# Three dense maps at the end of a graph network: another order for their pieces, result blocks and row norms

## The chip, the cores and the metric

The kernel runs on one core of a Trainium2 chip. The metric is the device time of one execution in microseconds (us). The core's engines work on their own instruction streams, each in order, and meet only at semaphores: TensorE (PE) for matrix products, VectorE (DVE) and ScalarE (ACT) for work by element, GpSimd (POOL) for index work early in this kernel, and SyncE (SP), whose queue issues most of the transfers.

## The reference

A graph network for 3125 nodes with 256 features each. Two parts, each behind a layer norm and a relu and each added to x. The first is three rounds of weighted sums over edges and two linear maps with batch norms. The second is what the change is about:

```python
e = relu(ea @ ee_w1 + ee_b1) @ ee_w2 + ee_b2
agg = segment_sum(x[src] + e, dst)            # over 53125 edges and one loop for each node
h = (1.0 + eps) * x + agg                     # 3125 x 256
h = relu(ln(h @ w1 + b1, g1, be1))            # 256 -> 1024: first map
h = relu(ln(h @ w2 + b2, g2, be2))            # 1024 -> 1024: second map
y = h @ w3 + b3                               # 1024 -> 256: third map
out = relu(ln(x + y, bn_g, bn_b))
```

`ln` is a norm over the features of a node, here over 1024 of them (256 at the end). All is float32.

## The kernel before

The edges' weights and counts are scattered into dense matrices in memory, and the aggregations are matrix products that stream these matrices through a ring of buffers. The last of them (`add_counts`, L1512) adds the counts times the features into eight PSUM banks, twice; DVE adds the banks to `S_T` (`add_sources`, L919), which is h above, transposed: features on partitions, nodes along the free axis.

The three last maps work on `S_T` in seven pieces of nodes, `MP`: four of 512 columns, two of 384 and one of 310. `MB[p]` lists the blocks of 128 nodes of piece p: four, four, four, four, three, three, three. `KH` is 8, `NM` is 7, and `CB` is 5. For a piece, each map of 1024 features makes eight outputs of 128 features, one after the other:

- PE multiplies into `bank[n_ % CB]`, n_ counting all outputs of the first and second maps in order (`first_map`, L1549: two products of 128 for an output; `second_map`, L1561: eight). Each float32 product is two matmul records in the trace. Before it writes a bank, PE waits on `m_sq` until ACT has taken the feature that was five outputs earlier.
- ACT copies the bank with its bias into `za` (first map) or `zb` (second), and its square into `sq`, a ring of two (`take_features`, L1196 and L1201).
- DVE adds the squares up in `acc` (`add_squares`, L945 and L948). The weights and biases are centred beforehand, so the mean of squares is the variance.
- PE sums `acc` over the partitions with a matrix of 1/1024 into bank 5 (`mean_squares`, L1572), ACT takes its square root (`row_deviation`, L1209), DVE its reciprocal, and multiplies the eight features with it (`scale_rows`, L956 and L959); ACT applies gain, bias and relu (`apply_rows`, L1217). Only then can the next map use a feature: in a second map's first output each product waits for its own feature on `m_re1`.

The third map makes one block of 128 nodes at a time from `zb` into bank 6 or 7 (`third_map`, L1582: eight products of 256 columns), DVE takes it (`take_result`, L966) and adds the residual, normalises and stores it into `y` (`finish_result`, L973 to L987); ACT makes the residual's row and the square root for it (`result_deviation`, L1225 and L1228). SP stores each finished block (L432).

The order on each engine is written out by hand. In PE's, behind the first map of piece 0 and its mean:

```python
for p in range(NM + 1):
    if p < NM:
        second_map(p)
    if p + 1 < NM:
        first_map(p + 1)
    if p < NM:
        mean_squares(1, p)
    if p:
        for b in MB[p - 1][:2]:
            third_map(b, p - 1)
    if p + 1 < NM:
        mean_squares(0, p + 1)
    if p:
        for b in MB[p - 1][2:]:
            third_map(b, p - 1)
```

So a second map is eight outputs without anything between them, and behind it stand the next piece's first map, the two means and the third map of the piece before. `za` is one buffer, `zb` two. On DVE the finishing of a result block stands between the sums of the second map's features, one piece later still.

Of the kernel before, what the change touches and what calls it, by code (L numbers as in the profile page):

```python
# [92 lines left out]
CB = 5  # L93


def build(nc, t, out):
    with ExitStack() as ctx:
# [64 lines left out]
        rstd = [put("rstd0", [P, 512], ht_at + 55296), put("rstd1", [P, 512], h_at)]  # L162
        sq = put("sq", [P, 2, 512], h_at + 2048)
        acc = [put(f"acc{i}", [P, 512], h_at + 6144 + 2048 * i) for i in range(2)]

# [59 lines left out]
        h1t = put("h1t", [P, 4, D], hg_at)  # L225
        t1t = put("t1t", [P, 2, D], hg_at + 4096)

        relT = own("relT", [P, GT, NGR])
# [266 lines left out]
        def _(dve):  # L495
# [440 lines left out]
            def add_squares(s, p, oc):  # L936
                w = MP[p][1]
                if oc == 0:
                    return
                dve.wait_ge(S["m_sq"], 16 * p + 8 * s + oc + 1)  # L940
                n_ = 7 * (2 * p + s) + oc - 1
                if oc == 1:
                    if p:
                        dve.wait_ge(S[("m_stat1", "m_stat2")[s]], p)
                    dve.tensor_tensor(acc[s][:, 0:w], sq[:, 0, 0:w], sq[:, 1, 0:w], ALU.add).then_inc(S["m_acc"], 1)  # L945
                else:
                    dve.wait_ge(S["m_acc"], n_)
                    dve.tensor_tensor(acc[s][:, 0:w], acc[s][:, 0:w], sq[:, oc % 2, 0:w], ALU.add  # L948
                                      ).then_inc(S["m_acc"], 1)

            def scale_rows(s, p):
                w = MP[p][1]
                z = za if s == 0 else zb[p % 2]
# [36 lines left out]
            for oc in range(KH):  # L990
                add_squares(0, 0, oc)
            for p in range(NM + 2):
                if p < NM:
                    scale_rows(0, p)
                if 2 <= p:
                    for b in MB[p - 2][2:]:
                        take_result(b)
                if 1 <= p <= NM:
                    scale_rows(1, p - 1)
                for oc in range(KH):  # L1000
                    if p < NM:
                        add_squares(1, p, oc)
                    if oc % 2 and 2 <= p and oc // 2 < len(MB[p - 2]):
                        finish_result(MB[p - 2][oc // 2])
# [3 lines left out]
                if 1 <= p <= NM:  # L1008
                    for b in MB[p - 1][:2]:
                        take_result(b)  # L1010


        @block.scalar
        def _(act):
# [176 lines left out]
            def take_features(s, p, oc):  # L1191
                n_ = 16 * p + 8 * s + oc
                w = MP[p][1]
                z = za if s == 0 else zb[p % 2]
                act.wait_ge(S["m_ch"], n_ + 1)
                act.activation(z[:, oc, 0:w], bank[n_ % CB][:, 0:w], ACT.Identity, bias=mb[:, s, oc:oc + 1])  # L1196
                if oc >= 2:
                    act.wait_ge(S["m_acc"], 7 * (2 * p + s) + oc - 1)
                elif p or s:
                    act.wait_ge(S["m_acc"], 7 * (2 * p + s))  # L1200
                act.activation(sq[:, oc % 2, 0:w], bank[n_ % CB][:, 0:w], ACT.Square, bias=mb[:, s, oc:oc + 1]  # L1201
                               ).then_inc(S["m_sq"], 1)
# [8 lines left out]

            def apply_rows(s, p):
                w = MP[p][1]
                z = za if s == 0 else zb[p % 2]
                for oc in range(KH):
# [13 lines left out]

            act.wait_ge(S["c_ev"], OUTS)  # L1230
            act.wait_ge(S["b_cen"], 2)
            for oc in range(KH):
                take_features(0, 0, oc)
            row_deviation(0, 0)
            for p in range(NM + 2):
                if p < NM:
                    apply_rows(0, p)
                if 1 <= p <= NM:
                    apply_rows(1, p - 1)
                for oc in range(KH):  # L1240
                    if p < NM:
                        take_features(1, p, oc)
                    if oc % 2 and 2 <= p and oc // 2 < len(MB[p - 2]):
                        result_deviation(MB[p - 2][oc // 2])
                if p + 1 < NM:
                    for oc in range(KH):
                        take_features(0, p + 1, oc)
                if p < NM:
                    row_deviation(1, p)
                if p + 1 < NM:  # L1250
                    row_deviation(0, p + 1)


        @block.tensor
        def _(pe):
# [282 lines left out]

            pe.wait_ge(S["w_cen"], DH + 2 * KH)
            pe.wait_ge(S["c_ev"], OUTS)  # L1540

            def first_map(p):
                c0, w = MP[p]
                for oc in range(KH):
                    n_ = 16 * p + oc
                    if n_ >= CB:
                        pe.wait_ge(S["m_sq"], n_ - CB + 1)
                    for kk in range(DH):
                        ins = pe.matmul(bank[n_ % CB][:, 0:w], w1[:, kk, oc * P:oc * P + P], S_T[:, kk, c0:c0 + w],  # L1549
                                        start=kk == 0, stop=kk == DH - 1)  # L1550
                    ins.then_inc(S["m_ch"], 1)

            def second_map(p):
                w = MP[p][1]
                for oc in range(KH):
                    n_ = 16 * p + 8 + oc
                    pe.wait_ge(S["m_sq"], n_ - CB + 1)
                    for kk in range(KH):
                        if oc == 0:
                            pe.wait_ge(S["m_re1"], KH * p + kk + 1)  # L1560
                        ins = pe.matmul(bank[n_ % CB][:, 0:w], w2[:, kk, oc * P:oc * P + P], za[:, kk, 0:w],  # L1561
                                        start=kk == 0, stop=kk == KH - 1)
                    ins.then_inc(S["m_ch"], 1)

            def mean_squares(s, p):
                w = MP[p][1]
                pe.wait_ge(S["m_acc"], 7 * (2 * p + s) + 7)
                if s:
                    pe.wait_ge(S["m_sd1"], p + 1)
                elif p:  # L1570
                    pe.wait_ge(S["m_sd2"], p)
                pe.matmul(bank[5][:, 0:w], meanm[:, :], acc[s][:, 0:w], start=True, stop=True  # L1572
# [12 lines left out]

            first_map(0)
            mean_squares(0, 0)
            pe.wait_ge(S["w3_in"], 16)
            for p in range(NM + 1):
                if p < NM:  # L1590
                    second_map(p)
                if p + 1 < NM:
                    first_map(p + 1)
                if p < NM:
                    mean_squares(1, p)
                if p:
                    for b in MB[p - 1][:2]:
                        third_map(b, p - 1)
                if p + 1 < NM:
                    mean_squares(0, p + 1)  # L1600
                if p:
                    for b in MB[p - 1][2:]:
                        third_map(b, p - 1)

# [25 lines left out]
```

## Time and profile before

| | |
|---|---|
| Median of 3 runs | 2168.49 us (2166.54 to 2172.27) |
| Profiled execution, its own time | 2165.95 us |
| Span of that execution | 2164.2 us |
| Mean granted clock of PE | 0.975 |
| PE busy | 2023.1 us (93%), 7007 matmuls |
| DVE busy | 822.0 us (38%) |
| ACT busy | 564.8 us (26%) |
| The three last maps | from 1596.05 us of the span to its end |

The profile is one execution of the program, recorded by the chip. Its times are us from the start of the span. An engine is busy while an instruction of it runs; matmuls are pipelined and their ends are modelled, so a matmul's start is firmer than its end. The granted clock is 1.00 at 2.4 GHz and 0.50 at 1.2 GHz.

### The profile page before, as it was taken

Reading aid. Unit: us, or ns where it says so; the run is one execution under the profiler, and the core shown is the slowest. Engines: PE = TensorE matmul, PEld = TensorE weight load, DVE = VectorE, ACT = ScalarE, POOL = GpSimd, SP = SyncE. Lnnn points to the kernel's source line nnn. Section 1 sums busy time; section 2 is a strip of 40 time slices with the busy share of each in tenths; the row PEclk is TensorE's granted clock in tenths of the full one; section 3 lists DMA queues with packets and bytes.
Section 4 is the critical chain, followed back from the end, with each engine's and each line's share of the span. In section 5 each row is a group of like instructions: output and inputs, shape, how many; then the busy total and the mean of one; then the engine's idle time right before and its main releaser. Section 6 shows DMA issues by size and latency. Waiting matters only on the chain.

```text
span 2164.2 us, 20266 instructions
## 1 busy us (share of the span) xinstructions
PE 2023.1 (93%) x7007; PEld 1169.1 (54%) x7007; DVE 822.0 (38%) x1570; ACT 564.8 (26%) x1039; POOL 818.5 (38%) x844
## 2 busy tenths in 40 slices
PE   6688999989999999999999999989989899999994
PEld 2366666644544544455544455458964354556673
DVE  8857777785011320000220000265430424535554
ACT  0164454410000240000330000442022533535451
POOL 0277777777777777777773000000000000000000
PEclk8899999999999999999999999989999999999998
DMA  8036668884454224444225444058820000000000
GB/s 268 11 115 214 211 232 301 311 327 155 150 149 149 89 61 149 152 153 156 74 74 146 149 152 150 0 198 277 316 76 0 0 0 8 5 8 10 8 9 14
DMA packets 108728, 271.90 MB, mean 126 GB/s; under 512 B 45775, under 2 KB 72990, under 8 KB 103251
## 3 DMA queue, kind: packets, MB, share of 16 engines
q1 hardware_dynamic: 67778, 189.79, 27.2%
q10 hardware_dynamic: 14224, 80.33, 9.8%
q0 software_dynamic: 26624, 0.48, 0.9%
q8 instruction: 58, 0.95, 0.2%
q14 instruction: 44, 0.35, 0.1%
HBM read 186.81 MB, written 83.70 MB: 125 GB/s over the span
## 4 chain that ended last, share of the span: by engine, by line
PE 90%; DVE 4%; issue 2%; ACT 2%; DMA 2%; SPq 0%; ACTq 0%; DVEq 0%
PE bank L1473 37%; PE bank L1561 16%; PE bank L1512 6%; PE bank L1441 6%; PE bank L1364 5%; PE bank L1350 4%; PE bank L1549 4%; PE bank L1582 4%; PE bank L1346 2%; PE bank L1271 2%; PE bank L1336 1%; PE bank L1312 1%; PE bank L1421 1%; DMA chunk<-in_edge_attr 1%; DMA ring<-C_d 1%
## 5 line engine op out<-in xcount | busy, mean ns | idle before, releaser
L1473 PE MATMUL bank<-ring,h_nm 128*128 128x512 f32 (+2 forms) x2100 | 798.7, 539 | 3.5 <-PE bank L1473 1.5
L1473 PEld LDWEIGHTS bank<-ring,h_nm 128*128 128x128 f32 x2100 | 394.7, 190 | 372.5 <-issue 199.4
L460 POOL DMA_INDIRECT A_d<-wS,idxA x416 | 417.7, 1004 | 214.6 <-issue 124.7
L460 POOL DMA_INDIRECT C_d<-cnt,idxC x416 | 398.3, 958 | 126.9 <-issue 126.5
L1561 PE MATMUL bank<-za,w 128*128 128x512 f32 (+2 forms) x896 | 341.2, 543 | 12.2 <-ACT za L1217 12.2
L1561 PEld LDWEIGHTS bank<-za,w 128*128 128x128 f32 x896 | 171.3, 192 | 180.1 <-issue 133.1
L646 DVE SCALAR_TENSOR_TENSOR emb<-bank,emb 128x512 fp32r<-128x512 f32 x208 | 133.9, 685 | 79.6 <-ACT emb L1078 58.4
L778 DVE BATCH_NORM_STATS2 bst<-HT 128x6 f32<-128x512 f32 (+2 forms) x42 | 26.3, 626 | 329.0 <-ACT HT L1118 329.0
L1155 ACT COPY PT<-bank 128x512 f32<-128x512 f32 (+2 forms) x28 | 14.9, 531 | 509.6 <-PE bank L1473 509.6
L1364 PE MATMUL bank<-emb,hot 128*128 128x512 f32 x416 | 124.9, 422 | 23.9 <-issue 23.1
L1078 ACT ACTIVATE emb<-bank 128x512 fp32r<-128x512 f32 x208 | 113.1, 596 | 108.2 <-PE bank L1350 108.2
L1512 PE MATMUL bank<-ring,h1hi 128*128 128x398 f32 (+1 forms) x350 | 131.4, 376 | 3.3 <-DMA ring<-C_d 2.9
L948 DVE TENSOR_TENSOR acc<-acc,sq 128x512 f32<-128x512 f32 (+2 forms) x84 | 52.4, 624 | 206.3 <-ACT sq L1201 206.1
L1512 PE MATMUL bank<-ring,h1lo 128*128 128x398 f32 (+1 forms) x350 | 128.6, 367 | 0.0
L1350 PE MATMUL bank<-ee,aT 64*128 64x256 f32 x832 | 110.5, 385 | 0.0
L827 DVE COPY h_nm<-bank 128x256 f32<-128x256 f32 (+1 forms) x50 | 21.1, 424 | 229.6 <-PE bank L1421 229.4
L1364 PEld LDWEIGHTS bank<-emb,hot 128*128 128x128 f32 x416 | 70.6, 189 | 69.0 <-issue 43.2
L1582 PE MATMUL bank<-w,zb 128*128 128x256 f32 (+1 forms) x400 | 91.2, 387 | 10.7 <-DVE y L966 6.9
L1582 PEld LDWEIGHTS bank<-w,zb 128*128 128x128 f32 (+1 forms) x400 | 75.1, 190 | 28.1 <-issue 8.5
L1350 PEld LDWEIGHTS bank<-ee,aT 64*128 64x128 f32 x832 | 81.9, 192 | 10.0
L1549 PE MATMUL bank<-S_T,w 128*128 128x512 f32 (+2 forms) x224 | 85.1, 538 | 1.6 <-DVE S_T L919 1.6
L1196 ACT ACTIVATE zb<-bank,mb 128x512 f32<-128x512 f32 (+2 forms) x56 | 35.2, 629 | 182.7 <-PE bank L1561 182.6
(188 smaller groups left out, 1892.0 us busy)
## 6 DMA issues: line engine op xcount, KB each, us to landing
ring<-A_d SPq DMA_DIRECT2D x75, 795.0 KB, 4.3
ring<-A_d SPq DMA_DIRECT2D x75, 768.0 KB, 4.3
C_d<-zt ACTq DMA_DIRECT2D x25, 1564.0 KB
ring<-C_d SPq DMA_DIRECT2D x25, 795.0 KB, 4.3
ring<-C_d SPq DMA_DIRECT2D x25, 768.0 KB, 4.1
chunk<-in_edge_attr SPq DMA_DIRECT2D x103, 128.0 KB
A_d<-wS,idxA POOLq DMA_INDIRECT x416
C_d<-cnt,idxC POOLq DMA_INDIRECT x416, 2.6
```

The lines of the kernel that those rows point to most:

```text
L460: pool.indirect_dma_start(dram[:, :], bass.IndirectOffsetOnAxis(ap=idx[:, j:j + 1], axis=0), values[:, j:j + 1], None).then_inc(S[f"{name} ...
L646: dve.scalar_tensor_tensor(emb[:, slot, 2 * r:2 * r + 2, 1, :], bank[2 + 2 * slot + r][:, :].rearrange("p (j f) -> p j f", j=2), 0.0, emb[ ...
L948: dve.tensor_tensor(acc[s][:, 0:w], acc[s][:, 0:w], sq[:, oc % 2, 0:w], ALU.add).then_inc(S["m_acc"], 1)
L1078: act.activation(emb[:, g % 2, 2 * r:2 * r + 2, 0, :], bank[2 + 2 * (g % 2) + r][:, :].rearrange("p (j f) -> p j f", j=2), ACT.Relu).then_ ...
L1350: ins = pe.matmul(pair[h][:, r * D:r * D + D], aT[h * EA:h * EA + EA, g % 2, r, :], ee1[h * EA:h * EA + EA, :], start=False, stop=r == 1)
L1364: ins = pe.matmul(bank[6 + u % 2][:, :], hot[:, g % 2, j, :], emb[:, g % 2, j % 2 * 2 + j // 2, :, :].rearrange("p h f -> p (h f)"), start ...
L1441: ins = pe.matmul(bank[o_ % 8][:, 0:n], w[:, l, kk, m * P:m * P + P], src[:, kk, c0:c0 + n], start=kk == 0, stop=kk == DH - 1)
L1473: ins = pe.matmul(bank[q][:, 0:w], h_nm[:, k, m * P:m * P + P], ring[:, n_ % NSLOT, at:at + w], start=opens, stop=closes)
L1512: ins = pe.matmul(bank[q][:, 0:w], part_[:, k, m * P:m * P + P], ring[:, n_ % NSLOT, at:at + w].bitcast(F32R), start=k == 0 and h == 0, st ...
L1549: ins = pe.matmul(bank[n_ % CB][:, 0:w], w1[:, kk, oc * P:oc * P + P], S_T[:, kk, c0:c0 + w], start=kk == 0, stop=kk == DH - 1)
L1561: ins = pe.matmul(bank[n_ % CB][:, 0:w], w2[:, kk, oc * P:oc * P + P], za[:, kk, 0:w], start=kk == 0, stop=kk == KH - 1)
L1582: ins = pe.matmul(bank[6 + b % 2][0:r, 0:D], zb[p % 2][:, kk, at:at + r], w3[:, kk, :], start=kk == 0, stop=kk == KH - 1)
```

## The change

The units (0, p) and (1, p) are the first and second map of piece p. `SEQ` gives their new order on the banks: (0, 0), (0, 1), then (1, p) and (0, p + 2) for each p, so the first map runs two pieces ahead and `za` becomes two buffers. A mean stands between outputs of another unit: that of (0, p + 1) behind output 0 of the second map of p, that of (1, p) behind output 1 of the first map of p + 2. The blocks of the third map of piece p - 1 stand behind outputs 3, 4, 5, 6 of the second map of p (behind 4 and 6 in the last piece). ACT and DVE follow the same order, `apply_rows` in two halves between features; `finish_result` follows `take_result` directly. `sq` becomes a ring of four. The first map of piece 0 waits for single banks in place of all of DVE's additions. `za`, `acc`, `sq` and `rstd` lie at other addresses.

```diff
+SEQ = [(0, 0), (0, 1)]
+for _p in range(NM):
+    SEQ += [(1, _p)] + [(0, _p + 2)] * (_p + 2 < NM)
+POS = {u: n for n, u in enumerate(SEQ)}
+SQ = 4
+THIRD = (3, 4, 5, 6)
+THIRD_LAST = (4, 6)
+MSEQ = [(0, 0)]
+for _p in range(NM):
+    MSEQ += [(0, _p + 1)] * (_p + 1 < NM) + [(1, _p)]
...
-        za = put("za", [P, KH, 512], ht_at)
+        za = [put(f"za{i}", [P, KH, 512], (ht_at, h_at)[i]) for i in range(2)]
...
+        sq = put("sq", [P, SQ, 512], wt_at + 8192)
...
             dve.wait_ge(S["rows_in"], 16 * len(rows))
             for oc in range(KH):
                 add_squares(0, 0, oc)
-            for p in range(NM + 2):
-                if p < NM:
-                    scale_rows(0, p)
-                if 2 <= p:
-                    for b in MB[p - 2][2:]:
+            for oc in range(KH // 2):
+                add_squares(0, 1, oc)
+            scale_rows(0, 0)
+            for oc in range(KH // 2, KH):
+                add_squares(0, 1, oc)
+            for p in range(NM):
+                at = THIRD if p + 1 < NM else THIRD_LAST
+                for oc in range(KH):
+                    add_squares(1, p, oc)
+                    if oc == 1:
+                        if p + 1 < NM:
+                            scale_rows(0, p + 1)
+                        else:
+                            scale_rows(1, p - 1)
+                    if p and oc in at and at.index(oc) < len(MB[p - 1]):
+                        b = MB[p - 1][at.index(oc)]
                         take_result(b)
-                if 1 <= p <= NM:
-                    scale_rows(1, p - 1)
...
+                        finish_result(b)
+                if p + 2 < NM:
                     for oc in range(KH):
-                        add_squares(0, p + 1, oc)
...
+                        add_squares(0, p + 2, oc)
+                if p != NM - 2:
+                    scale_rows(1, p)
+            for b in [*MB[NM - 2][len(THIRD_LAST):], *MB[NM - 1]]:
+                take_result(b)
+                finish_result(b)
...
             def take_features(s, p, oc):
...
+                if oc >= SQ:
+                    act.wait_ge(S["m_acc"], 7 * u + max(oc - SQ, 1))
+                elif u:
+                    act.wait_ge(S["m_acc"], 7 * (u - 1) + 4 + oc)
...
-            act.wait_ge(S["c_ev"], OUTS)
+            act.wait_ge(S["b_done"], NB)
...
+            for p in range(NM):
+                at = THIRD if p + 1 < NM else THIRD_LAST
                 for oc in range(KH):
...
+                    take_features(1, p, oc)
+                    if oc == 0:
+                        if p + 1 < NM:
+                            row_deviation(0, p + 1)
+                        else:
+                            row_deviation(1, p - 1)
+                    elif oc < 3:
+                        if p + 1 < NM:
+                            apply_rows(0, p + 1, oc - 1)
+                        else:
+                            apply_rows(1, p - 1, oc - 1)
+                    if p and oc in at and at.index(oc) < len(MB[p - 1]):
+                        result_deviation(MB[p - 1][at.index(oc)])
+                if p + 2 < NM:
                     for oc in range(KH):
...
+                        take_features(0, p + 2, oc)
+                if p != NM - 2:
                     row_deviation(1, p)
...
+                    for half in range(2):
+                        apply_rows(1, p, half)
+            for b in [*MB[NM - 2][len(THIRD_LAST):], *MB[NM - 1]]:
+                result_deviation(b)
...
+            def first_map(p, ocs):
...
+                    if p < 2 and oc < CB:
+                        pe.wait_ge(S["c_ev"], OUTS if p else DH * NG0 + oc + 1)
...
             def second_map(p):
...
                     ins.then_inc(S["m_ch"], 1)
+                    if oc == 0:
+                        if p + 1 < NM:
+                            mean_squares(0, p + 1)
+                        else:
+                            mean_squares(1, p - 1)
+                    if p and oc in at and at.index(oc) < len(MB[p - 1]):
+                        third_map(MB[p - 1][at.index(oc)], p - 1)
...
-            first_map(0)
+            pe.wait_ge(S["w_cen"], DH + KH)
+            first_map(0, range(KH))
+            first_map(1, range(KH // 2))
             mean_squares(0, 0)
+            first_map(1, range(KH // 2, KH))
...
-            for p in range(NM + 1):
-                if p < NM:
-                    second_map(p)
-                if p + 1 < NM:
-                    first_map(p + 1)
-                if p < NM:
+            for p in range(NM):
+                second_map(p)
+                if p + 2 < NM:
+                    first_map(p + 2, range(2))
                     mean_squares(1, p)
...
+                    first_map(p + 2, range(2, KH))
+            for b in MB[NM - 2][len(THIRD_LAST):]:
+                third_map(b, NM - 2)
+            mean_squares(1, NM - 1)
+            for b in MB[NM - 1]:
+                third_map(b, NM - 1)
```

## Rows read from the trace of the kernel before

**Rows 1.** Timeline of PE: start, us, instruction, count [idle before it, what ended that]

```profile
1596.05 13.97 PE L1549 MATMUL bank<-S_T,w 128*128 128x512 f32 x32 [1.56 <-DVE S_T L919]
1612.11 1.12 PE L1572 MATMUL bank<-acc,meanm 128*128 128x512 f32 x2 [2.08 <-DVE acc L948]
1619.07 56.59 PE L1561 MATMUL bank<-za,w 128*128 128x512 f32 x128 [5.83 <-ACT za L1217]
...
1691.47 1.13 PE L1572 MATMUL bank<-acc,meanm 128*128 128x512 f32 x2 [1.22 <-DVE acc L948]
1698.42 57.86 PE L1561 MATMUL bank<-za,w 128*128 128x512 f32 x128 [5.83 <-ACT za L1217]
...
1854.91 7.07 PE L1582 MATMUL bank<-w,zb 128*128 128x256 f32 x32
...
1869.58 55.10 PE L1561 MATMUL bank<-za,w 128*128 128x512 f32 x128
...
2078.74 33.67 PE L1561 MATMUL bank<-za,w 128*128 128x310 f32 x128 [0.57 <-ACT za L1217]
2113.95 0.79 PE L1572 MATMUL bank<-acc,meanm 128*128 128x310 f32 x2 [1.54 <-DVE acc L948]
...
2128.90 7.82 PE L1582 MATMUL bank<-w,zb 128*128 128x256 f32 x32 [3.80 <-ACT zb L1217]
2143.61 5.60 PE L1582 MATMUL bank<-w,zb 128*53 128x256 f32 x16 [6.90 <-DVE y L966]
```

**Rows 2.** Windows: length, busy time and count by engine, granted clock, DMA share, GB/s

```profile
1610.00:1614.00 4.00, 1.15 (x3) 0.30 (x2) 1.04 (x3) 1.95 (x3) 0.00 (x0) 1.00 0.00 0
1619.00:1622.00 3.00, 2.93 (x4) 1.41 (x5) 3.00 (x6) 3.00 (x5) 0.00 (x0) 0.51 0.00 0
1712.00:2112.00 400.00, 399.43 (x1228) 232.57 (x1226) 178.26 (x337) 169.01 (x301) 0.00 (x0) 1.00 0.02 7
```

**Rows 3.** Timeline of ACT and DVE at the head of the three maps

```profile
1610.06 0.69 ACT L1196 ACTIVATE za<-bank,mb 128x512 f32<-128x512 f32 x1 [0.45 <-PE bank L1549]
1610.65 0.68 ACT L1201 ACTIVATE sq<-bank,mb 128x512 f32<-128x512 f32 x1
...
1613.99 3.35 DVE L956 RECIPROCAL rstd<-rstd 128x512 f32<-128x512 f32 x1 [1.94 <-ACT rstd L1209]
1617.38 4.91 DVE L959 TENSOR_TENSOR za<-za,rstd 128x512 f32<-128x512 f32 x8
1618.11 5.75 ACT L1217 ACTIVATE za<-za,v_L_gnn_be,v_L_gnn_g 128x512 f32<-128x512 f32 x8 [4.15 <-DVE za L959]
```

**Rows 4.** Timeline of ACT and DVE behind the last second map

```profile
2114.77 0.52 ACT L1209 ACTIVATE rstd<-bank,epsc 128x310 f32<-128x310 f32 x1 [1.40 <-PE bank L1572]
2125.47 2.08 DVE L956 RECIPROCAL rstd<-rstd 128x310 f32<-128x310 f32 x1
...
2128.11 4.40 ACT L1217 ACTIVATE zb<-zb,v_L_gnn_be,v_L_gnn_g 128x310 f32<-128x310 f32 x8 [12.81 <-DVE zb L959]
2133.03 0.43 DVE L973 TENSOR_TENSOR y<-y,h1b 128x256 f32<-128x256 f32 x1 [2.22 <-ACT h1b L1225]
...
2136.41 0.42 DVE L973 TENSOR_TENSOR y<-y,h1b 128x256 f32<-128x256 f32 x1
...
2149.25 0.42 DVE L966 TENSOR_TENSOR y<-bank,r_L_gnn_b 128x256 f32<-128x256 f32 x1 [5.36 <-PE bank L1582]
2149.59 0.41 DVE L973 TENSOR_TENSOR y<-y,h1b 128x256 f32<-128x256 f32 x1
...
2159.35 0.42 DVE L987 SCALAR_TENSOR_TENSOR y<-y,x_nm 128x256 f32<-128x256 f32 x1
```

**Rows 5.** Waits of PE: who waited for what, total us, times, longest

```profile
PE bank L1473 <- PE bank L1473: 1.5, 5, 0.3
```

**Rows 6.** Timeline of ACT inside a second map, a result block's square root

```profile
1900.29 0.29 ACT L1228 ACTIVATE ysd<-ymv,epsc 128x1 f32<-128x1 f32 x1 [1.29 <-DVE ymv L977]
```

**Rows 7.** Groups of instructions by line: busy us, mean ns, idle before

```profile
L1041 ACT ACT_TABLE_LOAD x1 | 1.3, 1283 | 33.1 <-issue 33.1
```

More of the change, by code:

```diff
@@ L161, in build @@
         h1b = put("h1b", [P, 2, D], ht_at + 53248)
-        rstd = [put("rstd0", [P, 512], ht_at + 55296), put("rstd1", [P, 512], h_at)]
-        sq = put("sq", [P, 2, 512], h_at + 2048)
-        acc = [put(f"acc{i}", [P, 512], h_at + 6144 + 2048 * i) for i in range(2)]
+        acc = [put(f"acc{i}", [P, 512], h_at + 16384 + 2048 * i) for i in range(2)]
         tblC = put("tblC", [NR, RE], ht_at)
@@ L226, in build @@
         t1t = put("t1t", [P, 2, D], hg_at + 4096)
+        rstd = [put(f"rstd{i}", [P, 512], hg_at + 2048 * i) for i in range(2)]
         relT = own("relT", [P, GT, NGR])
@@ L1191, in take_features @@
             def take_features(s, p, oc):
[L1192 removed]
+                u = POS[s, p]
+                n_ = 8 * u + oc
                 w = MP[p][1]
[L1194 removed]
+                z = (za, zb)[s][p % 2]
                 act.wait_ge(S["m_ch"], n_ + 1)
                 act.activation(z[:, oc, 0:w], bank[n_ % CB][:, 0:w], ACT.Identity, bias=mb[:, s, oc:oc + 1])
[L1197 to L1201, printed above, removed]
+                if oc >= SQ:
+                    act.wait_ge(S["m_acc"], 7 * u + max(oc - SQ, 1))
+                elif u:
+                    act.wait_ge(S["m_acc"], 7 * (u - 1) + 4 + oc)
+                act.activation(sq[:, oc % SQ, 0:w], bank[n_ % CB][:, 0:w], ACT.Square, bias=mb[:, s, oc:oc + 1]
                                ).then_inc(S["m_sq"], 1)
@@ L1210, in row_deviation, with apply_rows @@
                                ).then_inc(S[("m_sd1", "m_sd2")[s]], 1)
-            def apply_rows(s, p):
+            def apply_rows(s, p, half):
                 w = MP[p][1]
-                z = za if s == 0 else zb[p % 2]
-                for oc in range(KH):
+                z = (za, zb)[s][p % 2]
+                for oc in range(half * KH // 2, (half + 1) * KH // 2):
                     act.wait_ge(S[("m_mu1", "m_mu2")[s]], KH * p + oc + 1)
@@ L1233, in _ @@
                 take_features(0, 0, oc)
+            for oc in range(KH // 2):
+                take_features(0, 1, oc)
             row_deviation(0, 0)
-            for p in range(NM + 2):
-                if p < NM:
-                    apply_rows(0, p)
-                if 1 <= p <= NM:
-                    apply_rows(1, p - 1)
-                for oc in range(KH):
[L1241 to L1245, printed above, removed]
+            for oc in range(KH // 2, KH):
+                take_features(0, 1, oc)
+            for half in range(2):
+                apply_rows(0, 0, half)
+            for p in range(NM):
+                at = THIRD if p + 1 < NM else THIRD_LAST
+                for oc in range(KH):
+                    take_features(1, p, oc)
[12 more added lines that the diff above has]
+                if p + 2 < NM:
                     for oc in range(KH):
-                        take_features(0, p + 1, oc)
-                if p < NM:
+                        take_features(0, p + 2, oc)
+                if p != NM - 2:
                     row_deviation(1, p)
-                if p + 1 < NM:
-                    row_deviation(0, p + 1)
+                    for half in range(2):
+                        apply_rows(1, p, half)
+            for b in [*MB[NM - 2][len(THIRD_LAST):], *MB[NM - 1]]:
+                result_deviation(b)
         @block.tensor
@@ L1537, in _ @@
                     turn_rows(k + 1)
-            pe.wait_ge(S["w_cen"], DH + 2 * KH)
-            pe.wait_ge(S["c_ev"], OUTS)
-            def first_map(p):
+            def first_map(p, ocs):
                 c0, w = MP[p]
-                for oc in range(KH):
-                    n_ = 16 * p + oc
+                for oc in ocs:
+                    n_ = 8 * POS[0, p] + oc
+                    if p < 2 and oc < CB:
+                        pe.wait_ge(S["c_ev"], OUTS if p else DH * NG0 + oc + 1)
                     if n_ >= CB:
@@ L1560, in second_map @@
                             pe.wait_ge(S["m_re1"], KH * p + kk + 1)
-                        ins = pe.matmul(bank[n_ % CB][:, 0:w], w2[:, kk, oc * P:oc * P + P], za[:, kk, 0:w],
+                        ins = pe.matmul(bank[n_ % CB][:, 0:w], w2[:, kk, oc * P:oc * P + P], za[p % 2][:, kk, 0:w],
                                         start=kk == 0, stop=kk == KH - 1)
                     ins.then_inc(S["m_ch"], 1)
+                    if oc == 0:
[5 more added lines that the diff above has]
+                        third_map(MB[p - 1][at.index(oc)], p - 1)
             def mean_squares(s, p):
                 w = MP[p][1]
[L1567 to L1571, printed above, removed]
+                pe.wait_ge(S["m_acc"], 7 * POS[s, p] + 7)
+                i = MSEQ.index((s, p))
+                if i:
+                    before, piece = MSEQ[i - 1]
+                    pe.wait_ge(S[("m_sd1", "m_sd2")[before]], piece + 1)
                 pe.matmul(bank[5][:, 0:w], meanm[:, :], acc[s][:, 0:w], start=True, stop=True
```

32 lines of the change are left out of this document (8 added, 24 removed).

## The prediction

> **What bounds the kernel now.** I read the timeline of TensorE (PE) first, over the stretch of the last three maps, from 1596.05 us of the span on. It is to show two things: PE runs matmuls almost without a break, and its breaks stand at the two ends of the stretch. At the head PE pauses 1.56 us for VectorE's (DVE's) last additions, 2.08 for the sum of squares of piece 0, 5.83 before the second map of piece 0, then 1.22 and again 5.83 for piece 1 [rows 1]. From the third piece on the third map's blocks and the means cover everything; the next pause is 0.57 before the last second map. That map ends at 2078.74 + 33.67 = 2112.41, a moment I call T. Behind it come pauses of 1.54, 3.80 and 6.90 and, after PE's last matmul, DVE's work on the last blocks [rows 1]. The span ends at 2164.2, so 51.8 us lie behind T.
>
> Next I read the windows for the granted clock. After the pause of 2.08 the clock was still 1.00 (2.4 GHz); after that of 5.83 it was 0.51 (1.2 GHz); in the middle it is 1.00 throughout [rows 2]. The price of the two long pauses beyond their own length stands in the timeline: the second map takes 56.59 and 57.86 us behind them and 55.10 undisturbed, so 1.49 + 2.76 = 4.25 us more [rows 1].
>
> Last I read ScalarE (ACT) and DVE beside PE, at the head [rows 3] and behind T [rows 4]. At the head a second map waits for a chain in series: sum, mean, deviation, a reciprocal of 3.35 us, a scaling, a normalisation. Behind T the deviation of piece 6 is there at 2114.77 + 0.52 = 2115.29, but DVE's reciprocal starts at 2125.47: DVE's program first takes the three blocks of piece 5 from PE.
>
> **The change, part by part.** The matmuls, their shapes and number stay; so do ACT's and DVE's operations and the stores on SP's queue (the store of a block still follows its last DVE operation, in block order). No queue gets another DMA. All in front of 1594.49 (1596.05 less 1.56) is unchanged code.
>
> *Start.* The first map of piece 0 no longer waits for all of DVE's additions, only for the bank it writes. PE still waits for its own last matmuls; such a wait cost 0.30 us elsewhere [rows 5]. Gain 1.56 - 0.30 = 1.26.
>
> *Two first maps ahead.* In us from PE's first product: map of piece 0 to 13.9; four features of piece 1 to 20.9 (half of 13.97); the mean of piece 0 (its sum was there 2.1 after 13.9, so no wait) to 21.8; the other four to 28.7. ACT takes a feature in 1.27 (1610.06 to 1611.33), so it is through with the eighth at 30.0 and starts normalising then; DVE's chain is earlier: the deviation, 0.76 (1613.23 to 1613.99) behind ACT's feature 3 at 22.2, is there at 23.0, the reciprocal at 26.4, the first scaled feature 0.73 (1617.38 to 1618.11) later, at 27.1. PE starts 0.96 after ACT does (1618.11 to 1619.07), at 31.0 [rows 1, 3]. That leaves one pause of 31.0 - 28.7 = 2.3. Further on ACT gives a feature each 5.75 / 8 = 0.72 us and PE needs 55.10 / 64 = 0.86. The bounds: 0 if ACT is through earlier, 5.83 + 2.76 = 8.6 if it stays as it was with its clock. I take 2.3, and no loss of clock, since 2.3 is nearest to the 2.08 after which the clock was 1.00 [rows 2].
>
> The pauses that go: 2.08 + 5.83 + 1.22 + 5.83 + 0.57 = 15.53, and 4.25 of clock. For piece 1 and later the mean, deviation and scaling fall behind the first product of another second map; from there to their use lie at least seven more products.
>
> *Waits inside the second map.* New in PE's queue: behind product 0 a mean, behind products 3 to 6 (4 and 6 in the last map) a block of the third map. Behind each stand the remaining products. A mean waits for ACT's square and DVE's sum of a feature that PE ended at least two products of a first map, or one of a second map, earlier; that takes about 2.1 (1610.06 to 1612.11), and the narrowest cover is one product of 33.67 / 8 = 4.21, or two narrow features of about 2.1. Cost nothing, bound 0.5 at one place.
>
> ACT and DVE are queues in order, so their waits could come back to PE through the five banks: a product waits for the square of the feature five before it, so ACT may be late by four products, 27.5 us at 512 columns and 16.8 at 310 [rows 1]. ACT's longest absences, with the wide durations of rows 3: behind a first map 0.76 + 3.35 + 0.73 + 5.75 = 10.6; with the halves of the normalisation between features, the same 9.8 with one feature of 1.27 in it, 11.1; at a result block about 3.5 for PE's block and 1.9 until its square root. All lie below 16.8; this slack is the cover, and without it each microsecond past 16.8 would be PE's. That ACT waits for a block's statistics inside a second map is in the kernel before as well: 1.29 us before the square root, with PE in one unbroken run of 55.10 [rows 1, 6]. The four squares in place of two only lengthen ACT's lead. Cost of all these: nothing.
>
> For the last piece I walked it from PE's first product: product 1 ends at 2 x 4.21 + 0.7 = 9.1; feature and sum to 10.6; reciprocal, scaling and normalisation in halves, even at the wide durations, to 10.6 + 3.35 + 0.73 + 5.75 + 1.27 = 21.7. Block 19 wants the first of them at 5 x 4.21 + 0.7 = 21.8. No pause.
>
> *Two blocks more before T.* Blocks 19 and 20 of piece 5 move in front of T: 7.07 for two blocks, less their overlap; I take 6.9 [rows 1].
>
> New T = 2112.41 - 1.26 - 15.53 - 4.25 + 2.3 + 6.9 = 2100.6.
>
> *Behind T.* PE: block 21 to T + 3.5 (half of 6.9), then the mean, 0.79, to 4.25; ACT's square root, 0.03 + 0.52, to 4.8 [rows 1, 4]. DVE has nothing in front of the reciprocal now: 4.8. Before, from the reciprocal's start to ACT's normalisation 2128.11 - 2125.47 = 2.64, then 4.40, then 0.52 until block 19's first DVE operation at 2133.03: so block 21's comes at 4.8 + 2.64 + 4.40 + 0.52 = 12.4. Block to block is 2136.41 - 2133.03 = 3.38; the operation that takes a block from PE now stands between, 2149.59 - 2149.25 = 0.34: 3.72. Three steps, 11.2, bring block 24 to 23.5. Three blocks ran from 2149.59 to 2159.77, 10.18, so one is 10.18 - 6.76 = 3.42: 27.0. From there to the span's end is 2164.2 - 2159.77 = 4.4: T + 31.4 [rows 4]. PE is no longer late there: blocks 22 and 23 end 7.82 after a start at about 8.2, at 16.1, block 24 some 3.5 to 5.6 later, and DVE wants it at 23.2 [rows 1]. Even at half clock it is in time. What is late next is DVE's row of blocks.
>
> New end 2100.6 + 31.4 = 2132.0, 32.2 less than 2164.2: 18.7 in front of T, 13.5 behind (51.8 - 31.4 - 6.9).
>
> **Two rules against it.** ACT had one table load in the whole execution, 1.283 us, ahead of its first square root [rows 7]; the square roots between features cost none. The Trainium skill, ScalarE: Activation LUTs, section "Table sets: the hidden batching unit", wants calls batched by set of functions; this change spreads square roots between other functions. By its price of about 2.66 us a switch, an estimate for the five square roots behind T, two switches each, is 27 us, and the sum would be 5 us instead of 32; the trace disagrees.
>
> While PE cycled through its five banks the clock stayed 1.00 [rows 2]. The same skill, TensorE: Matmul & The Clock Gate, section "A second HAM failure mode: psum-queue depth-cycling", tells of a kernel whose short idles between groups of matmuls made the clock swing. If the inserted blocks did that here, each of the 21 could cost up to the 2.76 of the row behind a long pause, 58 us, and the sum would be 26 us of loss.
>
> **The rivals.** First, the head's pause stays (ACT comes to the normalisation late): 8.6 instead of 2.3, 6.3 less gain, 2142.6. Against it: the walk puts ACT at 30.0. Second, the gain behind T is not had (blocks 19 and 20 pause PE as they waited before): 13.5 less, 2149.8. For it: the walk had 0.1 us to spare; against it: with durations too wide for that piece. Third, on the other side: an inserted block holds PE. If PE had to wait out a whole block on DVE at each of the 21 places, 3.42 x 21 = 72 us, 2208; it decides from 32.2 / 21 = 1.5 us a block on. Against it: the slack of four products. Fourth, the clock swings as above: 2194. Fifth, square roots cost table loads: 2163. Sixth, the pauses merely move and nothing is won: 2168; against it, PE's work alone, without pauses, ends T at 2098.
>
> **How the numbers follow.** The profiled execution took 2165.95 with a span of 2164.2; the median of the runs is 2168.49. I take the difference from the median: 2168.49 - 32.2 = 2136.3. Chances: this forecast 0.80, the head's pause 0.06, the end 0.06, held blocks 0.04, clock 0.02, table loads 0.01, nothing won 0.01. The range 2131 to 2145 holds the first two: below by the 2.3 of the pause and the runs' scatter (2166.54 is 2 under the median), above by the first rival and the same scatter. A measurement of this kernel tells about 0.3%, 6.5 us. The table-load case lies just inside that: faster 0.92, same 0.02, slower 0.06.
>
> **What would show it.** In the profile after: the first map starts about 0.3 us after the last aggregation matmul; one pause near 2.3 us before the first second map, at clock 1.00; no other PE pause until T near 2100.6; the last reciprocal 4.8 after T, the blocks on DVE 3.7 apart, the end 31.4 after T. Wrong would be: a PE pause at a third-map block, second maps clearly over 55.1 plus 14 for four blocks, a clock under 1.00 between 1640 and 2100, or DVE idle between blocks 21 and 24.

## The result and the profile after

The median fell from 2167.51 to 2141.9 us (four runs each): ratio 0.9873, 95% interval 0.9842 to 0.9903. Measured again, with six runs against eleven, the ratio was 0.9839 (0.9817 to 0.9862). The forecast of 32.2 us less is a ratio of 0.9851 and lies in both intervals.

| us | before | after | forecast |
|---|---|---|---|
| span of the profiled execution | 2164.2 | 2138.0 | 2132.0 |
| first product of the first map | 1596.05 | 1601.55 | 1594.8 |
| from there to T, the end of the last second map | 516.4 | 504.7 | 505.8 |
| from T to the end | 51.8 | 31.7 | 31.4 |

Timeline of PE in the kernel after, which answers to [rows 1]:

```profile
1601.55 20.84 PE L1587 MATMUL bank<-S_T,w 128*128 128x512 f32 x48 [0.30 <-PE bank L1550]
1622.22 1.02 PE L1618 MATMUL bank<-acc,meanm 128*128 128x512 f32 x2
1623.08 7.03 PE L1587 MATMUL bank<-S_T,w 128*128 128x512 f32 x16
1632.26 7.11 PE L1600 MATMUL bank<-za,w 128*128 128x512 f32 x16 [2.15 <-ACT za L1241]
1639.20 1.02 PE L1618 MATMUL bank<-acc,meanm 128*128 128x512 f32 x2
...
1731.04 3.62 PE L1628 MATMUL bank<-w,zb 128*128 128x256 f32 x16
1734.49 7.03 PE L1600 MATMUL bank<-za,w 128*128 128x512 f32 x16
...
1856.52 2.74 PE L1587 MATMUL bank<-S_T,w 128*128 128x384 f32 x8
...
2101.92 4.34 PE L1600 MATMUL bank<-za,w 128*128 128x310 f32 x16
2106.09 3.62 PE L1628 MATMUL bank<-w,zb 128*128 128x256 f32 x16
2109.55 0.69 PE L1618 MATMUL bank<-acc,meanm 128*128 128x310 f32 x2
2114.26 12.54 PE L1628 MATMUL bank<-w,zb 128*128 128x256 f32 x48 [4.03 <-ACT zb L1241]
```

All the long pauses of [rows 1] are gone. Three are left: 0.30 at the start, 2.15 before the first second map, 4.03 behind T. A second map's output starts 3.45 us after the block in front of it: the block costs its own length and nothing else.

Windows of the kernel after (columns as in [rows 2]): three stretches of the unchanged code in front, then the maps from piece 0's second output to T:

```profile
1100.00:1110.00 10.00, 7.75 (x20) 3.68 (x19) 3.60 (x11) 7.96 (x13) 7.56 (x9) 0.83 0.02 2
1398.00:1406.00 8.00, 6.14 (x12) 2.51 (x11) 1.97 (x8) 6.91 (x11) 0.00 (x0) 0.79 0.00 0
1524.00:1534.00 10.00, 8.68 (x32) 8.67 (x33) 10.00 (x13) 0.00 (x0) 0.00 (x0) 0.66 0.94 361
...
1640.00:2106.00 466.00, 466.00 (x1399) 265.59 (x1398) 207.98 (x380) 192.77 (x340) 0.00 (x0) 1.00 0.02 6
```

The same three stretches of the code in the kernel before:

```profile
1098.00:1108.00 10.00, 7.74 (x24) 3.75 (x23) 3.94 (x12) 7.49 (x12) 7.62 (x8) 1.00 0.03 2
1395.00:1403.00 8.00, 6.14 (x16) 2.61 (x15) 2.21 (x8) 6.67 (x11) 0.00 (x0) 1.00 0.00 0
1519.00:1529.00 10.00, 8.18 (x42) 7.45 (x43) 10.00 (x13) 0.00 (x0) 0.00 (x0) 1.00 1.01 401
```

Here stand the 6 us by which the profiled span missed the forecast. PE's last aggregation matmul ends at 1601.24 in place of 1594.49, 6.75 later, and in these three places PE's clock fell in the execution after and not in the one before. The same instruction behind the pause of each place, in the timeline of PE, first in the kernel after, then in the kernel before:

```profile
1104.24 0.66 PE L1459 MATMUL bank<-ident,PT 128*128 128x128 f32 x4 [1.86 <-ACT PT L1152]
1102.97 0.66 PE L1421 MATMUL bank<-ident,PT 128*128 128x128 f32 x4 [1.87 <-ACT PT L1130]
...
1400.96 22.94 PE L1479 MATMUL bank<-HT,W 128*128 128x512 f32 x56 [1.86 <-ACT HT L1152]
1398.20 21.25 PE L1441 MATMUL bank<-HT,W 128*128 128x512 f32 x56 [1.86 <-ACT HT L1130]
...
1525.32 0.70 PE L1550 MATMUL bank<-ring,h1hi 128*128 128x398 f32 x1 [2.58 <-DMA ring<-C_d]
1520.82 0.45 PE L1512 MATMUL bank<-ring,h1hi 128*128 128x398 f32 x1 [2.86 <-DMA ring<-C_d]
```

The kernel after is 1.27, 2.76 and 4.50 late at these three, and 6.75 at the end. So the falls behind the three pauses stand for about 1.5, 1.7 and 2.3 us; the first 1.27 was there before them, and its cause stays open.

ACT and DVE at the head in the kernel after, answering to [rows 3]:

```profile
1623.35 0.69 DVE L960 TENSOR_TENSOR acc<-sq 128x512 f32<-128x512 f32 x1 [5.81 <-PE bank L1618]
...
1625.55 3.34 DVE L971 RECIPROCAL rstd<-rstd 128x512 f32<-128x512 f32 x1
1628.93 4.90 DVE L974 TENSOR_TENSOR za<-za,rstd 128x512 f32<-128x512 f32 x8
...
1631.30 5.74 ACT L1241 ACTIVATE za<-za,v_L_gnn_be,v_L_gnn_g 128x512 f32<-128x512 f32 x8
```

DVE's first scaled feature is there at about 1629.7; ACT starts at 1631.30 = 29.75 after the first product (the walk had 30.0), with no idle time in front. The pause is ACT's.

And behind T, 2106.26, answering to [rows 4]:

```profile
2110.82 2.09 DVE L971 RECIPROCAL rstd<-rstd 128x310 f32<-128x310 f32 x1 [3.08 <-ACT rstd L1233]
...
2113.47 4.40 ACT L1241 ACTIVATE zb<-zb,v_L_gnn_be,v_L_gnn_g 128x310 f32<-128x310 f32 x8 [2.68 <-DVE zb L974]
...
2118.39 0.42 DVE L988 TENSOR_TENSOR y<-y,h1b 128x256 f32<-128x256 f32 x1 [1.88 <-ACT h1b L1249]
...
2121.76 0.42 DVE L981 TENSOR_TENSOR y<-bank,r_L_gnn_b 128x256 f32<-128x256 f32 x1
2122.29 0.43 DVE L988 TENSOR_TENSOR y<-y,h1b 128x256 f32<-128x256 f32 x1
...
2133.12 0.42 DVE L1002 SCALAR_TENSOR_TENSOR y<-y,x_nm 128x256 f32<-128x256 f32 x1
```

The reciprocal comes 4.56 after T, block 21's first operation 12.1 after it, the next block's 3.90 later. The groups by line of the kernel after show the table load still once:

```profile
L1063 ACT ACT_TABLE_LOAD x1 | 1.3, 1283 | 33.1 <-issue 33.1
```

### The profile page after: what moved, and what is told of

Same layout as the page of the kernel before. It is cut to its first block, busy times and chain, and to the rows that moved or that the text cites. A ratio compares the mean times of both kernels' runs of the same rounds, so it can differ in the third digit from the quotient of the medians.

```text
span 2138.0 us, 20272 instructions
## 1 busy us (share of the span) xinstructions
PE 2022.9 (95%) x7007; PEld 1172.7 (55%) x7007; DVE 824.5 (39%) x1570; ACT 564.0 (26%) x1039; POOL 817.0 (38%) x844
## 3 DMA queue, kind: packets, MB, share of 16 engines
q1 hardware_dynamic: 67778, 189.79, 28.3%
## 4 chain that ended last, share of the span: by engine, by line
PE 91%; DVE 3%; issue 2%; DMA 2%; ACT 1%; SPq 0%; DVEq 0%; ACTq 0%
PE bank L1511 37%; PE bank L1600 16%; PE bank L1550 6%; PE bank L1479 6%; PE bank L1402 5%; PE bank L1388 4%; PE bank L1587 4%; PE bank L1628 4%; PE bank L1384 2%; PE bank L1309 2%; PE bank L1374 1%; PE bank L1350 1%; PE bank L1459 1%; DMA chunk<-in_edge_attr 1%; PE bank L1412 1%
## 5 line engine op out<-in xcount | busy, mean ns | idle before, releaser
L654 DVE TENSOR_TENSOR hot<-iota,relT 128x512 fp32r<-128x512 f32 x104 | 70.9, 681 | 7.7 <-ACT S_T L1086 7.7
```

What stands on the lines that cost most here:

```text
L654: dve.tensor_tensor(hot[:, slot, :, :], iota[:, :].unsqueeze(1).to_broadcast([P, GT, P]), relT[:, :, ds(g, 1)].to_broadcast([P, GT, P]), A ...
```

## The experiments

`x0_before` and `xa_after_again` are the two kernels once more; the other runs are edits of the kernel after. Since the front scatters, they are compared by two lengths of their own profile: from the first map's first product to T, and from T to the end ("whole" is both).

| run | first product at | to T | T to end | whole |
|---|---|---|---|---|
| before, first profile | 1596.05 | 516.4 | 51.8 | 568.2 |
| x0_before | 1596.22 | 516.4 | 51.8 | 568.3 |
| after, first profile | 1601.55 | 504.7 | 31.7 | 536.5 |
| xa_after_again | 1598.45 | 506.4 | 31.7 | 538.1 |
| x1_one_ahead | 1590.53 | 571.7 | 31.7 | 603.4 |
| x2_blocks_in_a_row | 1590.54 | 504.7 | 31.7 | 536.5 |
| x3_two_banks | 1587.13 | 508.9 | 31.6 | 540.6 |
| x4_one_block_less | 1592.79 | 501.3 | 39.1 | 540.3 |
| x5_mean_first | 1606.67 | 506.4 | 30.1 | 536.4 |
| x6_head_mean_earlier | 1597.78 | 502.3 | 31.7 | 534.0 |
| x7_tail_rows_earlier | 1596.37 | 506.4 | 28.3 | 534.7 |
| x8_head_and_tail | 1590.46 | 502.3 | 28.2 | 530.5 |

**Is the front slower by the change?** The kernel before and the kernel after once more, without an edit.

> The kernel before, unchanged. In the profile after the change the first map began 5.5 us later than before (1601.55 against 1596.05), though the code in front of it is the same but for a start that comes 1.26 earlier. Theory A (scatter: PE's clock falls to half in that front part now and then, not by the change): this run's front lies elsewhere in 1593 to 1605, its time from the first map's first product to the last second map's end stays at 516 within 1, and the rest at 51.8 within 0.5. Theory B (the change slows the front, by code or addresses): the front is 1596 again within 1.

> The changed kernel once more, timed in five rounds. Theory A (the front of 1601.55 in its profile was scatter): the front lies elsewhere in 1586 to 1607, its way from the first map to the end is again 536.5 or, if the clock falls in the pause of 2.15 us before the first second map, 538.1, and the gain over the kernel before is nearer to the predicted 32 us than to the 26 of the first four runs: ratio 0.984 to 0.988. Theory B (the change slows the front): front 1601 again, ratio 0.988 or above.

The kernel before came to the maps at 1596.22, as in its first profile, so theory A's bet on another front failed there, and theory B's came true. But two equal fronts do not show that it never scatters: from the maps on both profiles took 568.2 or 568.3, and its 11 runs of the second measurement lie between 2160.59 and 2179.67. The ten profiles with the change came between 1587 and 1607, 1595.2 in the mean, 0.9 before the kernel before; the start was to be 1.26 earlier. From their spread that mean is good to some 2 us, an estimate. So no slowing of the front by the change shows; a profile's place on the time axis is worth some 10 us either way. The ratio of the second measurement, 0.9839, lies just past the edge of what theory A gave. Its profile also shows the other case of the 2.15 us pause, in the timeline of PE and the windows:

```profile
1629.16 8.77 PE L1600 MATMUL bank<-za,w 128*128 128x512 f32 x16 [2.15 <-ACT za L1241]
```

```profile
1629.16:1631.00 1.84, 1.84 (x2) 0.81 (x3) 1.84 (x4) 1.84 (x3) 0.00 (x0) 0.50 0.00 0
```

The pause is as long as in the first profile, but behind it the clock was at 1.2 GHz, and the first output took 8.77 in place of 7.11. Of the seven profiles with this pause, four took 7.11 and three 8.76 to 8.79; those three are the ones with 506.4 to T.

**The spread without the second piece ahead.** PE's part of the edit, shortened; ACT and DVE follow the same order.

```diff
-    SEQ += [(1, _p)] + [(0, _p + 2)] * (_p + 2 < NM)
+    SEQ += [(1, _p)] + [(0, _p + 1)] * (_p + 1 < NM)
...
-                if p + 2 < NM:
-                    first_map(p + 2, range(2))
+                if p + 1 < NM:
+                    first_map(p + 1, range(2))
                     mean_squares(1, p)
-                    first_map(p + 2, range(2, KH))
+                    first_map(p + 1, range(2, KH))
+                    mean_squares(0, p + 1)
...
```

> The change without the first map two pieces ahead: the third map's blocks stand between the second map's outputs as after the change, but the next piece's first map comes behind the second map, one piece ahead, and its mean right behind it. Theory (the two parts need each other: blocks moved into a second map no longer cover the chain in front of the next one): seven pauses of PE of about 8 us at 512 columns, 6.5 at 384, 6 at 310, for mean and norm together, and about 2 us of clock behind each; 60 us more than after the change from the first map to the end (about 597 in place of 536.5), so slower than before (568). Rival (the spread of the blocks is what wins): 536.5 within 5.

Whole 603.4, 67 more than after the change and 35 more than before it. Timeline of PE and windows of this run:

```profile
1687.55 1.13 PE L1591 MATMUL bank<-acc,meanm 128*128 128x512 f32 x2 [2.08 <-DVE acc L961]
1694.50 30.34 PE L1578 MATMUL bank<-za,w 128*128 128x512 f32 x64 [5.83 <-ACT za L1230]
```

```profile
1690.00:1694.50 4.50, 0.00 (x0) 0.03 (x1) 4.47 (x4) 0.96 (x2) 0.00 (x0) 0.50 0.00 0
1694.50:1698.00 3.50, 3.50 (x4) 1.48 (x5) 3.50 (x7) 3.50 (x6) 0.00 (x0) 0.50 0.00 0
```

The pauses of 2.08 and 5.83 that the kernel before had twice now stand at every piece (1.58 and 4.03 at the narrowest), 50.2 us in all, 48 more than after the change; the other 19, 2.7 a piece where 2 were expected, come with them, the clock above all (0.50 in the second window, behind the pause). In the kernel before, the third map's blocks covered this chain from piece 2 on. Moved into the second map they cover it no longer; the first map two pieces ahead must be there first.

**The blocks without the spread.** The function that all three engines then ask for the blocks behind an output:

```diff
+def blocks_behind(p, oc):
+    if p == 0:
+        return []
+    if p + 1 < NM:
+        return MB[p - 1] if oc == 6 else []
+    return [MB[p - 1][THIRD_LAST.index(oc)]] if oc in THIRD_LAST else []
```

> The change, but in pieces 1 to 5 all blocks of the third map stand in a row behind output 6 of the second map instead of one behind each of outputs 3 to 6 (the last piece as after the change). Theory (PE has four outputs of slack; a block costs PE its 3.45 us wherever it stands): 536.5 within 1 from the first map to the end, no pause of PE between pieces. Rival (the spread itself matters: DVE and ACT hold PE when blocks follow one another): at each of five pieces PE waits for DVE's 3.9 us a block, for two blocks about 2 to 8 us a piece, 546 to 575.

Whole 536.46 against 536.45. Timeline of PE, and its waits from the maps' start to T:

```profile
1740.63 13.98 PE L1635 MATMUL bank<-w,zb 128*128 128x256 f32 x64
1754.45 7.03 PE L1607 MATMUL bank<-za,w 128*128 128x512 f32 x16
```

```profile
PE bank L1607 <- ACT za L1248: 2.1, 1, 2.1
PE bank L1594 <- PE bank L1557: 0.3, 1, 0.3
```

Four blocks in one run of 13.98, the next output right behind, no new wait. The rival is out: in pieces 1 to 5 it is of no consequence whether the blocks are spread over outputs 3 to 6 or stand in a row behind output 6. Not run was the other half, the first map two pieces ahead with the blocks left behind the second map, and no run varies the ring of four squares alone.

**The slack of the banks.** `CB = 5` becomes `CB = 2`.

> The change with two banks for the maps' outputs instead of five, so that ACT may be late by one output and not by four. The prediction set ACT's longest absences, 10.6 and 11.1 us, against a slack of four outputs. Theory by that comparison (an absence longer than the slack of 6.9 us, 4.2 at 310 columns, is PE's): pauses of 3.7 and 4.2 us at each piece, some 45 us more than 536.5. Rival (an absence begins while PE still works on the output that ACT takes next, so less than one output of it counts; walked through, ACT takes output 0 at 12 us, and output 2 starts at 14.6): 536.5 within 3.

Whole 540.6: 4.1 more, far from 45, a little over the rival's 3. Timeline of PE in this run:

```profile
1842.10 3.08 PE L1587 MATMUL bank<-S_T,w 128*128 128x384 f32 x8
...
1947.83 10.59 PE L1600 MATMUL bank<-za,w 128*128 128x384 f32 x32 [1.46 <-ACT sq L1225]
```

The first row starts 254.97 after the maps' beginning; in the kernel after the same group starts at 1856.52 - 1601.55 = 254.97. So through the pieces of 512 columns two banks cost nothing. The loss is in the narrow pieces: their first maps are slower (3.08 against 2.74 for two features), and one second map waits 1.46. The prediction's rule, ACT's whole absence against the slack, was too strict; the rival's walk fits better, by which most of an absence passes while PE still works on the output that ACT will take next.

**One block less before T.** `THIRD_LAST = (4, 6)` becomes `(4,)`.

> The change with one block of piece 5 less in front of T, the end of the last second map (it stands behind output 4 only, so blocks 20 and 21 follow T). Theory (behind T the blocks go through DVE one by one, 3.9 us each, and PE's 3.45 are nothing there): T 3.45 earlier, the rest 31.7 + 3.45 for the later reciprocal + 3.9 for a block more on DVE = 39.1, the whole from the first map to the end 536.45 + 3.9 = 540.3. Rival (PE's work is only moved past T): 536.5.

From T 39.05, whole 540.31. Theory, within 0.1: 3.45 of PE's work moved past T cost 3.45 there, as the reciprocal waits for it, and 3.9 of DVE's besides.

**The last mean first, then the residual rows early.** The first diff is the edit of `x5_mean_first`. `x7_tail_rows_earlier` has it too, and moves ACT's residual rows of blocks 21 and 22 in front of the last normalisation (second diff, shortened; `LAST` are blocks 21 to 24).

```diff
+            mean_squares(1, NM - 1)
             for b in MB[NM - 2][len(THIRD_LAST):]:
                 third_map(b, NM - 2)
-            mean_squares(1, NM - 1)
```

```diff
+                if p == NM - 1:
+                    for b in LAST[:2]:
+                        residual_row(b)
                 if p != NM - 2:
                     row_deviation(1, p)
...
```

> The change with the last mean in front of block 21's third map instead of behind it. Theory (the chain behind T starts with the mean, which PE could make at T + 1.5 and makes at T + 3.4): the whole 1.7 to 1.9 shorter, 534.6 to 534.8, all of it behind T. Rival (DVE's row of four blocks sets the end, whenever the mean comes): 536.5.

> As the run with the last mean first, and ACT makes the residual rows of blocks 21 and 22 before the last normalisation instead of behind it, so that DVE can begin block 21 when its scaling is done. Theory (block 21 waits for its residual row behind ACT's normalisation, from T + 10.0 to T + 12.1): DVE begins it at about T + 8.7, ACT's square root for it comes behind the normalisation and holds it by 0.4, the end at T + 28.6: 533.3 from the first map to the end. Rival (PE's third map of the next blocks holds DVE then, blocks 22 to 24 still wait for the normalisation at T + 10): 534.7 as in that run.

From T 30.06 and 28.33, 1.7 and 3.4 less than 31.74. In both the clock fell in the head's pause (506.37 and 506.40 to T, some 1.7 more than without a fall), so their wholes, 536.43 and 534.73, came out at the rivals' numbers. Without the fall they are 534.8 and 533.1, beside 534.6 to 534.8 and 533.3 of the theories, and the lengths behind T decide for the theories. Timeline of DVE, first in the one (T 2113.04), then in the other (T 2102.77):

```profile
2115.96 2.09 DVE L971 RECIPROCAL rstd<-rstd 128x310 f32<-128x310 f32 x1 [1.44 <-ACT rstd L1233]
...
2123.52 0.43 DVE L988 TENSOR_TENSOR y<-y,h1b 128x256 f32<-128x256 f32 x1 [1.88 <-ACT h1b L1249]
```

```profile
2105.68 2.09 DVE L972 RECIPROCAL rstd<-rstd 128x310 f32<-128x310 f32 x1 [1.43 <-ACT rstd L1234]
...
2111.47 0.42 DVE L989 TENSOR_TENSOR y<-y,h1b 128x256 f32<-128x256 f32 x1
```

The reciprocal starts 2.9 after T in both. In the one DVE then waits for the residual row and begins block 21 at T + 10.5; in the other it begins at T + 8.7.

**The head's mean earlier.** PE's and ACT's parts of the edit; DVE's sums follow.

```diff
-            first_map(1, range(KH // 2))
+            first_map(1, range(2))
             mean_squares(0, 0)
-            first_map(1, range(KH // 2, KH))
+            first_map(1, range(2, KH))
...
-            for oc in range(KH // 2):
+            for oc in range(2):
                 take_features(0, 1, oc)
             row_deviation(0, 0)
-            for oc in range(KH // 2, KH):
+            for oc in range(2, 5):
+                take_features(0, 1, oc)
+            apply_rows(0, 0, 0)
+            for oc in range(5, KH):
                 take_features(0, 1, oc)
-            for half in range(2):
-                apply_rows(0, 0, half)
+            apply_rows(0, 0, 1)
```

> The change with piece 0's mean behind two features of piece 1 instead of four, and ACT's first half of the normalisation behind feature 4 of piece 1 instead of feature 7. Theory (the pause of 2.15 is ACT's, which normalises only when all features of piece 1 are taken): the pause falls to 0 to 0.4, T comes 1.8 to 2.1 earlier, 502.6 to 502.9 from the first map on. Rival (the pause is DVE's chain of sum, reciprocal and scaling): with the mean 3.4 us earlier it goes as well, but when ACT still came at its old place it would stay; this run alone does not part these two, the trace does, by what released PE and when DVE's first scaled feature was there against ACT's start.

To T 502.34. Timeline of PE and ACT:

```profile
1615.88 10.46 PE L1589 MATMUL bank<-S_T,w 128*128 128x512 f32 x24
1626.18 7.04 PE L1602 MATMUL bank<-za,w 128*128 128x512 f32 x16
```

```profile
1622.38 2.92 ACT L1241 ACTIVATE za<-za,v_L_gnn_be,v_L_gnn_g 128x512 f32<-128x512 f32 x4
```

No pause is left; T comes 2.4 earlier, 0.3 more than expected (a pause of 2.15 costs 2.31 from start to start, see T below). By the trace of the kernel after it had been ACT that came last, at 1631.30 with the scaled feature there at 1629.7; this run moved both.

**Both ends together.**

> The earlier mean and normalisation at the head together with the earlier mean and residual rows behind T. Theory (the two are independent, and without a pause there is nothing in which the clock could fall): T at 502.3 from the first map on, the rest 28.3, together 530.6, 5.8 us less than the changed kernel without a fall of the clock and 7.5 less than with one; the ratio to the kernel before about 0.003 lower than that of the changed kernel in the same call. Rival (they share a resource, ACT's or DVE's turn): 532 or more.

Whole 530.54 for 530.6 expected. The two are independent. Over five runs its ratio to the kernel before was 0.9808 (0.9783 to 0.9832), median 2123.68 against 2168.33; the changed kernel beside it had 0.9839, with an interval that overlaps this one. By the medians (2123.68 and 2134.39) and by the whole this is the fastest version here.

## Why the prediction was right, step by step

The direction, the mechanism and the size hold: from the first map on, 568.2 became 536.5, 31.7 less (30.1 where the clock fell). The forecast of 32.2 has 1.26 of the start in it, which lies in front of the first map, so 30.9 of it belong beside the 31.7.

- *Start.* 0.30 of pause, as taken from [rows 5].
- *Head.* 2.15 for 2.3, and by the cause named. The walk missed a wait that the change adds: DVE's sums of piece 1 share `acc` with piece 0 and wait for its mean ([5.81 <-PE] above), so the reciprocal came at 24.0 and not at 23.0 after the first product. ACT, later still, hid it.
- *No loss of clock there.* Right in four of seven profiles; in three the fall cost 1.65 us. The prediction took this from one row behind one pause of 2.08; that the first profile kept the clock was luck. The upper bound of 8.6 had too long a pause and too large a fall in it.
- *Waits inside the second map.* None, as forecast; x2 and x3 show that the cover was wider than the prediction's rule made it.
- *T.* 504.7 for 505.8. The 1.1 is a mis-sized term: the five pauses were priced at the 15.53 that the brackets give, and a bracket counts from the modelled end of the matmul in front. Without a pause the next matmul starts a little before that end, as these lines of the kernel before show:

```profile
1675.49 13.90 PE L1549 MATMUL bank<-S_T,w 128*128 128x512 f32 x32
1689.22 1.02 PE L1572 MATMUL bank<-acc,meanm 128*128 128x512 f32 x2
```

From the first map's start to the mean it is 13.73 here, and with the pause of 2.08 it was 16.06 (1596.05 to 1612.11 [rows 1]), so the pause cost 2.33. From start to start the five pauses cost 16.65, and the 2.15 that is left costs 2.31 (1623.08 to 1632.26, 9.18, for 6.87 without a pause).

- *Behind T.* 31.7 for 31.4. The step of 3.72 a block is 3.90: taking a block and its next operation lie 0.53 apart (2121.76 to 2122.29), where 0.34 came from a row whose taken block was not the next to be worked on [rows 4].
- *The two rules.* One table load again over the whole execution; the clock 1.00 from 1640 to 2106, with 21 blocks and the means between a unit's outputs, and PE busy for all 466.00 us of it. The 27 us of the prediction did not follow from the Trainium skill, ScalarE: Activation LUTs, section "Table sets: the hidden batching unit", which counts relu, copy and identity in every set; between the five square roots behind T ACT runs only relus, and the one load of the trace agrees. The Trainium skill's case of bank cycling (TensorE: Matmul & The Clock Gate, section "A second HAM failure mode: psum-queue depth-cycling") has idles of PE between groups of matmuls; here there were none.
- *The rivals.* Held blocks, table loads, swinging clock and "nothing won" are out by the trace. So is the pause at block 19, for which the walk had 0.1 us to spare: ACT's last normalisation for it ends at 2084.58, 2.1 before PE starts the block at 2086.67. The head's pause was the nearest: its clock, not its length.

What the prediction did not have is the scatter of the front. It took the runs' scatter as 2 us below the median; the fronts of ten profiles alone spread over 20 us. So where in its range a median of a few runs falls was partly luck: 2141.9 the first time and 2134.39 the second, for 2136.3.

## What to carry to other kernels

Walk each chain engine by engine with the rows' own durations, and ask of each pause which engine comes last: that told the 2.15 us to 0.15, and moving that engine's work took it away. Before moving work out of a gap, ask what chain it covered there: the same move without a second piece ahead cost 67 us. Compare kernels whose fronts scatter by the length of the stage that was changed, not by the span.

## What the runs showed of the hardware

A pause of 2.15 us of PE kept the full clock in four profiles and was followed by 1.2 GHz in three, with the same work of PE in front of it. Behind the pauses of 4.03 to 5.83 us in front of a second map the granted clock was 0.50 in all eleven cases (two in each profile of the kernel before, seven in `x1_one_ahead`). Behind the pause of 3.80 us after T it was 1.00 in one profile of the kernel before (two blocks in 7.82 us) and 0.50 in the other (9.64); the time behind T was 51.8 in both. In code that was the same, the clock fell behind pauses of 1.86 to 2.58 us in one execution (0.83, 0.79 and 0.66 over 8 to 10 us) and not behind those of 1.86 to 2.86 us in another.
